# A perceiver kernel on eight cores: quartered query-key weights, a rope in three parts and scores among the key transposes

**Profiler page.** How to read it: one execution, slowest core, us unless ns; L and a number is a source line. 1 busy time by engine, 2 the same in 40 slices (tenths; PEclk the granted TensorE clock), 3 DMA queues, 4 the chain that set the end, 5 groups by cost and what they waited for, 6 DMA issues and landing times.

```text
span 241.4 us, 5186 instructions; the slowest of 8 cores (239.1 to 241.4 us)
## 1 busy us (share of the span) xinstructions
PE 227.0 (94%) x1633; PEld 179.9 (75%) x1638; DVE 140.3 (58%) x328; ACT 98.1 (41%) x183; POOL 128.5 (53%) x121
## 2 busy tenths in 40 slices
PE   6399999999999999999888999998999999999995
PEld 2399696766766666666665999995548579999994
DVE  3306686654559555785487674444657868734432
ACT  2005547845545444332351524536403132453340
POOL 3707692659689799840666505886704200035540
PEclk9659999999999999999999999999999999999999
DMA  6999992002999994000000003799990000087000
GB/s 96 249 330 261 375 285 87 0 3 79 287 314 307 328 301 181 0 3 0 0 3 3 3 1 130 271 344 301 312 324 21 0 1 3 4 292 295 3 0 23
DMA packets 7030, 35.12 MB, mean 145 GB/s; under 512 B 1180, under 2 KB 1756, under 8 KB 4764
## 3 DMA queue, kind: packets, MB, share of 16 engines
q1 hardware_dynamic: 7004, 34.80, 45.3%
HBM read 34.66 MB, written 0.13 MB: 144 GB/s over the span
## 4 chain that ended last, share of the span: by engine, by line
PE 83%; DVE 5%; DMA 4%; issue 4%; ACT 2%; POOL 1%; SPq 0%; DVEq 0%; ACTq 0%; POOLq 0%
PE bank L1285 22%; PE bank L530 10%; PE bank L1311 9%; PE bank L478 6%; PE bank L497 5%; PE bank L503 5%; PE bank L398 4%; DMA la_wqr<-in_wqr 4%; PE bank L370 2%; PE bank L97 2%; PE bank L410 2%; PE bank L468 2%; PE bank L562 1%; PE bank L1015 1%; PE bank L105 1%
## 5 line engine op out<-in xcount | busy, mean ns | idle before, releaser
L1334 POOL TENSOR_TENSOR down_low<-ring,down_high 128x1024 fp32r<-128x1024 f32 (+1 forms) x14 | 32.5, 2332 | 43.7 <-ACT down_high L1326 42.2
L753 DVE TENSOR_REDUCE la_nm<-bank 128x1 f32<-128x400 f32 x64 | 35.9, 572 | 22.6 <-PE bank L478 21.0
L1285 PE MATMUL bank<-xT,ring 128*128 128x128 f32 (+1 forms) x408 | 47.8, 275 | 0.0
L1285 PEld LDWEIGHTS bank<-xT,ring 128*128 128x128 f32 (+1 forms) x408 | 46.6, 191 | 0.1
L716 ACT ACTIVATE la_PT<-bank 128x512 f32<-128x512 f32 x48 | 26.8, 597 | 21.0 <-PE bank L503 19.3
L798 POOL TENSOR_TENSOR la_PS<-la_PS,la_PT 128x1024 f32<-128x1024 f32 x12 | 28.5, 2375 | 8.8 <-ACT la_PT L716 7.9
L478 PE MATMUL bank<-la_KThi,la_Q 128*128 128x400 f32 x64 | 23.3, 387 | 0.6 <-ACT la_KThi L703 0.4
L530 PE MATMUL bank<-la_PT,la_KV 128*64 128x256 f32 x192 | 23.8, 386 | 0.0
L497 PE MATMUL bank<-la_Q,la_KThi 128*128 128x512 f32 (+1 forms) x52 | 21.0, 407 | 0.0
L97 PE MATMUL bank<-idle 128*128 128x512 bf16 x71 | 18.8, 405 | 2.2 <-DVE idle L732 1.9
L503 PE MATMUL bank<-la_Q,la_KTlo 128*128 128x512 f32 (+1 forms) x52 | 20.5, 397 | 0.1
(11 more groups left out here) (245 smaller groups left out, 419.9 us busy)
## 6 DMA issues: line engine op xcount, KB each, us to landing
ring<-in_f_stream SPq DMA_DIRECT2D x13, 1536.0 KB, 12.6
la_wo<-in_woT SPq DMA_DIRECT2D x1, 2048.0 KB, 24.1
la_wkcq<-in_wkcq SPq DMA_DIRECT2D x2, 768.0 KB, 10.8
ring<-in_f_stream SPq DMA_DIRECT2D x1, 1152.0 KB, 8.5
la_wq<-in_wq SPq DMA_DIRECT2D x2, 512.0 KB, 10.4
la_wq<-in_wq SPq DMA_DIRECT2D x1, 1024.0 KB, 17.8
la_wqr<-in_wqr SPq DMA_DIRECT2D x2, 384.0 KB, 12.0
la_raw<-in_ctx SPq DMA_DIRECT2D x2, 384.0 KB
```

The lines of the kernel that those rows point to most:

```text
L753: dve.tensor_reduce(self.nm[:, k, c:c + 1], self.psS[i % 2][:, 0:min(b, KEYS) - a], AX.X, ALU.max).then_inc(self.s_mx, 1)
L1285: last = pe.matmul(bank[g % 2][0:rows, i * P:(i + 1) * P], self.weight(g, i, k, c, rows), xT[:, c, :], start=(c == 0), stop=(c == HC - 1))
L1334: pool.tensor_tensor(self.ring.low[n % 3][:, 0:tiles, :], self.ring.down(n)[:, 0:tiles, :], self.ring.high[n % 3][:, 0:tiles, :].bitcast(F ...
```

**Starting point.**

- time, median of 3: 243.21 us (242.62 to 243.35)
- the profiled execution: 242.97 us, span of its slowest core (core 4) 241.4 us
- spans of cores 0 to 7: 239.1, 240.2, 239.3, 240.5, 241.4, 239.3, 239.2, 240.8 us
- mean granted clock of cores 0 to 7: 1.000, 0.986, 0.986, 0.986, 0.977, 0.984, 0.986, 0.986
- granted clock of core 4 at 0-6, 6-12, 12-18, 18-24, 24-30 us: 1.00, 0.69, 0.50, 0.95, 1.00
- the same of core 0: 1.00 throughout
- busy share of core 4: PE, DVE, ACT, POOL: 94%, 58%, 41%, 53%
- busy share of the DMA engines of core 4 at 6-12, 12-18, 18-24 us: 0.97, 1.05, 1.01

**Task.**

```python
q_hk = (hidden_q @ Wq.T).reshape(b, s, H, K)              # hidden_q = layernorm(x); H = 16, K = 128
q_big = jnp.einsum('bshk,hkq->bshq', q_hk, w_kc_q)
kv_rope = kv_c * cos[None] + _rotate_half(kv_c) * sin[None]  # kv_c: latents, 1601 x 64
q_r = jnp.einsum('bshq,hqr->bhsr', q_big, W_qr)
k_r = jnp.einsum('bld,hdr->bhlr', kv_rope, W_kr)
scores = jnp.einsum('bhsr,bhlr->bhsl', q_r, k_r)
attn = jax.nn.softmax(scores, axis=-1)
ctx_c = jnp.einsum('bhsl,bld->bhsd', attn, kv_rope)
ctx_lat = jnp.einsum('bhsd,hkd->bhsk', ctx_c, w_kc_kv)
out = ctx_lat.reshape(b, s, H * K) @ Wo.T
...
x = x + _L0_xattn_ref(_layernorm(x, axis=-1), ctx_512, ...)
x = x + _L0_attn_ref(...)
x = x + _L0_ffn_ref(...)
x = x + _L1_xattn_ref(...)
x = x + _L1_attn_ref(...)
x = x + _L1_ffn_ref(...)
```

**Change tried.** The query-key weights are stored in four parts instead of two; the first two are loaded first, each with its own semaphore, the last two together. SyncE waits for GpSimd's constants only ahead of the first latents. VectorE's part of the rope of batch 0 becomes two parts of four tiles, with the low part of the first queries between them; the low part of the second queries follows the maximum of the second score. TensorE begins with 16 warming products instead of 10, multiplies the first quarter of the weights ahead of the transposes of the normalised tokens, and runs four warming products ahead of the first key transposes. Only the first group of keys is transposed ahead of the first score, the second behind the first score, the last two behind the second. The pieces of the second half start behind the third score, so four of them instead of two follow the sixteenth.

```diff
--- before.py
+++ after.py
@@ -262,10 +262,10 @@
         self.t2 = sb(first, "t2", [DK, HEADS, 2, DC])
         self.qT = sb(first, "qT", [DK, HEADS, TOK])
         self.wq = sb(first, "wq", [P, 2, HC, PAIRS * DK])
-        self.wkcq = sb(first, "wkcq", [CC, 2, 2, PAIRS, DK])
-        self.wqr = sb(first, "wqr", [CC, 2, 2, PAIRS, RR])
-
-        self.s_aw, self.s_ctx_in = ([sem(f"{n}{i}") for i in range(2)] for n in ("aw", "ctx_in"))
+        self.wkcq = sb(first, "wkcq", [CC, 4, 2, 4, DK])
+        self.wqr = sb(first, "wqr", [CC, 4, 2, 4, RR])
+
+        self.s_aw, self.s_ctx_in = [sem(f"aw{i}") for i in range(3)], [sem(f"ctx_in{i}") for i in range(2)]
         self.s_wq = [sem(f"wq{n}") for n in range(3)]
         self.s_wkr, self.s_prod = ([sem(f"{n}{i}") for i in range(2)] for n in ("wkr", "prod"))
         self.s_rope = [sem(f"rope{i}") for i in range(3)]
@@ -296,23 +296,30 @@
 
     def loads(self, sp):
         src = self.core.src
-        sp.wait_ge(self.core.s_const, 1)
         def latents(b):
 
             sp.dma_start(self.raw[b][:, 0:KT - 1, :],
                          src["ctx"][b, 0:(KT - 1) * P, :].rearrange("(p t) d -> p t d", t=KT - 1)).then_inc(self.s_ctx_in[b], 16)
             sp.dma_start(self.raw[b][0:KLAST, KT - 1, :], src["ctx"][b, (KT - 1) * P:KEYS, :]).then_inc(self.s_ctx_in[b], 16)
-        sp.dma_start(self.wkcq[:, 0], src["wkcq"][0]).then_inc(self.s_aw[0], 16)
-        sp.dma_start(self.wqr[:, 0], src["wqr"][0]).then_inc(self.s_aw[0], 16)
-        for n in range(2):
+        def key_query(q):
+
+            sp.dma_start(self.wkcq[:, q], src["wkcq"][q]).then_inc(self.s_aw[min(q, 2)], 16)
+            sp.dma_start(self.wqr[:, q], src["wqr"][q]).then_inc(self.s_aw[min(q, 2)], 16)
+
+        def query(n):
 
             cols = slice(4 * n * DK, (4 * n + 4) * DK)
             sp.dma_start(self.wq[:, 0, :, cols], src["wq"][0][:, :, cols]).then_inc(self.s_wq[n], 16)
+        for q in (0, 1):
+            key_query(q)
+        for n in range(2):
+            query(n)
         sp.dma_start(self.wkr[:, 0:4], src["wkr"][0]).then_inc(self.s_wkr[0], 16)
         sp.dma_start(self.table[:], src["rope_table"]).then_inc(self.s_ctx_in[0], 16)
+        sp.wait_ge(self.core.s_const, 1)
         latents(0)
-        sp.dma_start(self.wkcq[:, 1], src["wkcq"][1]).then_inc(self.s_aw[1], 16)
-        sp.dma_start(self.wqr[:, 1], src["wqr"][1]).then_inc(self.s_aw[1], 16)
+        for q in (2, 3):
+            key_query(q)
         sp.dma_start(self.wkr[:, 4:8], src["wkr"][1]).then_inc(self.s_wkr[1], 16)
         sp.dma_start(self.wq[:, 1], src["wq"][1]).then_inc(self.s_wq[2], 16)
         latents(1)
@@ -329,20 +336,20 @@
 
     def rope(self, eng, part):
 
-        b, t0, t1 = ((0, 0, 8), (0, 8, KT), (1, 0, KT))[part]
+        b, t0, t1 = ((0, 0, 4), (0, 4, 8), (0, 8, KT), (1, 0, KT))[part]
         half, n = DC // 2, t1 - t0
         raw, prod, table = (t[:, t0:t1] for t in (self.raw[b], self.prod[b].rearrange("p i t d -> p t i d"), self.table))
         pairs = lambda x: x.rearrange("p t (i two) -> p t i two", two=2)
         freq = lambda which, i0, k: table[:, :, which, i0:i0 + k].unsqueeze(3).broadcast_to([P, n, k, 2])
         eng.wait_ge(self.s_ctx_in[b], 32 if b else 48)
-        done = self.s_prod[min(part, 1)]
+        done = self.s_prod[part // 2]
         eng.tensor_tensor(pairs(prod[:, :, 0, :]), pairs(raw[:, :, :]), freq(0, 0, half), ALU.mult).then_inc(done, 1)
         for to, at, i0 in ((0, half, 0), (half, 0, half // 2)):
             eng.tensor_tensor(pairs(prod[:, :, 1, to:to + half]), pairs(raw[:, :, at:at + half]),
                               freq(1, i0, half // 2), ALU.mult).then_inc(done, 1)
-        eng.wait_ge(done, 6 if part == 2 else 3)
+        eng.wait_ge(done, 3 * (part % 2) + 3)
         both = lambda i: prod[:, :, i, :].unsqueeze(2).broadcast_to([P, n, 2, DC])
-        eng.tensor_tensor(self.KV[b][:, t0:t1, :, :], both(0), both(1), ALU.add).then_inc(self.s_rope[part], 1)
+        eng.tensor_tensor(self.KV[b][:, t0:t1, :, :], both(0), both(1), ALU.add).then_inc(self.s_rope[max(part - 1, 0)], 1)
 
     def key_round(self, b, g):
         kts = range(4 * g, min(4 * g + 4, KT))
@@ -363,12 +370,13 @@
 
     def project_weights(self, pe, hg, j):
 
-        if j == 0:
-            pe.wait_ge(self.s_aw[hg], 32)
+        q, i = 2 * hg + j // 2, 2 * (j % 2)
+        if j % 2 == 0:
+            pe.wait_ge(self.s_aw[min(q, 2)], 64 if q >= 2 else 32)
         for cc in range(2):
             for k in range(2):
                 last = pe.matmul(self.bank_at[hg][64 * k:64 * k + 64, j * P:(j + 1) * P],
-                                 self.wqr[:, hg, cc, 2 * j + k, :], self.wkcq[:, hg, cc, 2 * j + k, :],
+                                 self.wqr[:, q, cc, i + k, :], self.wkcq[:, q, cc, i + k, :],
                                  start=(cc == 0), stop=(cc == 1))
         if j == 3:
             last.then_inc(self.s_at, 1)
@@ -391,6 +399,9 @@
         h = 4 * n + i
         if i == 0:
             pe.wait_ge(self.s_wq[min(n, 2)], 16)
+            if n == 2:
+
+                pe.wait_ge(self.s_Qlo, 2)
             if n == 3:
 
                 pe.wait_ge(self.s_kraw, 4)
@@ -414,10 +425,12 @@
 
     def weights_tensor(self, pe, norm, norm_banks):
         pe.wait_ge(self.core.s_idle, 1)
-        self.core.keep_warm(pe, self.bank_q[0], 10)
+        self.core.keep_warm(pe, self.bank_q[0], 16)
+        for j in range(2):
+            self.project_weights(pe, 0, j)
         pe.wait_ge(self.core.s_ident, 1)
         norm.tensor(pe, norm_banks)
-        for j in range(4):
+        for j in range(2, 4):
             self.project_weights(pe, 0, j)
         norm.wait_out(pe)
         for i in range(4):
@@ -426,29 +439,36 @@
             self.key_weights(pe, 0, part)
         for i in range(4):
             self.heads_queries(pe, 1, i, norm.xT)
-        for n in range(2):
-            for part in range(2):
-                self.latent_queries(pe, n, part)
-        for g in range(4):
-            self.keys_tensor(pe, 0, g)
+        for part in range(2):
+            self.latent_queries(pe, 0, part)
+        for part in range(2):
+            self.latent_queries(pe, 1, part)
+        self.core.keep_warm(pe, self.psS[0], 4)
+        self.keys_tensor(pe, 0, 0)
 
         pe.wait_ge(self.s_ones, 2)
-        pe.wait_ge(self.s_Qlo, 2)
+        pe.wait_ge(self.s_Qlo, 1)
         pieces = ([(self.project_weights, 1, j) for j in range(4)] + [(self.heads_queries, 2, i, norm.xT) for i in range(4)]
                   + [(self.key_weights, 1, part) for part in range(2)] + [(self.heads_queries, 3, i, norm.xT) for i in range(4)]
                   + [(self.latent_queries, n, part) for n in (2, 3) for part in range(2)])
         for i in range(16):
             if i < 4:
                 pe.wait_ge(self.s_khi, i + 1)
+            if i == 8:
+                pe.wait_ge(self.s_Qlo, 2)
             self.score(pe, 0, i)
-            step, *args = pieces[i]
+            if i < 2:
+                for g in ((1,), (2, 3))[i]:
+                    self.keys_tensor(pe, 0, g)
+                continue
+            step, *args = pieces[i - 2]
             step(pe, *args)
-        for step, *args in pieces[16:]:
+        for step, *args in pieces[14:]:
             step(pe, *args)
 
     def keys_tensor(self, pe, b, g):
 
-        pe.wait_ge(self.s_rope[2 if b else g // 2], 1)
+        pe.wait_ge(self.s_rope[2 if b else g // 2], 2 if g == 1 and not b else 1)
         if b and g:
             pe.wait_ge(self.s_klo, 4 * b + g)
         for kt in self.key_round(b, g)[0]:
@@ -737,8 +757,8 @@
         norm.vector(dve, link)
         norm.out_vector(dve, norm_banks)
         self.rope(dve, 0)
-        for n in range(2):
-            self.queries_low(dve, n)
+        self.queries_low(dve, 0)
+        self.rope(dve, 1)
 
     def keys_vector(self, dve, b, g):
         _, c0, n = self.key_round(b, g)
@@ -810,6 +830,8 @@
     def vector(self, dve, link):
         for i in range(16):
             self.maximum(dve, 0, i)
+            if i == 1:
+                self.queries_low(dve, 1)
         self.negative_maxima(dve, 0)
         for n in (2, 3):
             self.queries_low(dve, n)
@@ -856,7 +878,7 @@
         pool.wait_ge(self.s_ones, 2)
 
     def parts_gpsimd(self, pool):
-        self.rope(pool, 1)
+        self.rope(pool, 2)
         pool.wait_ge(self.s_rope[1], 1)
         for g in range(4):
             _, c0, n = self.key_round(0, g)
@@ -865,7 +887,7 @@
                                self.KThi[0][0:64, c0:c0 + n].bitcast(F32), ALU.subtract).then_inc(self.s_klo, 1)
 
         pool.wait_ge(self.s_klo, 4)
-        self.rope(pool, 2)
+        self.rope(pool, 3)
 
     def gpsimd(self, pool, link):
         for u in range(self.UNITS - 1):
@@ -1947,9 +1969,9 @@
 
     import numpy as np
     d = {"rope_table": rope_table()}
-    halves = lambda w: w.reshape(w.shape[0], w.shape[1], 2, PAIRS, w.shape[3]).transpose(2, 0, 1, 3, 4)
```

(5 more changed lines are left out.)

**Estimate beforehand.** Core 4, the slowest, was taken as bound by TensorE behind a load. The third score 2.5 us sooner, less 1.2 us of work moved later, gave about 1.3 us net gain and 242.0 us, range 240.9 to 243.5.

**Effect.** The edit cost 3.7% of the run time.

The changed kernel takes 251.63 us (250.56 to 253.26) beside 242.92 us before: a ratio of 1.037, 95% interval 1.033 to 1.041, or 8.7 us. The span of the slowest core, now core 1, is 249.1 us; all eight lie between 246.4 and 249.1.

What follows compares the result with a forecast made beforehand.

Steps and rivals of the forecast that it cites:

- TensorE idles less and should keep its clock: Early work on core 4: TensorE starts on half the weights after six more warming products, avoiding 12 to 18 us at half clock.
- A net gain of 1.3 us on the slowest core, which lasts: Core 4: third score 2.5 us sooner, less 1.2 us of work moved later; about 1.3 us kept to the end.
- The third score at 24.5 us: Core 4: nine transposes behind score two put the third score at about 24.5 us instead of 27.01.
- The end of the second part of VectorE's rope: Ahead of score two on core 4: near 22.2 us, 21.51 as before plus 0.7 for the low part ahead.
- two more pieces: Two pieces of work previously between the first scores, 0.59 us each, come later and take back 1.2 us.
- Strongest way to slower: GpSimd's chain, about a microsecond later, 244.1 us: Last two key groups transposed after score two: copies, GpSimd's low key parts and second-batch rope about 1 us later, 244.1 us.
- lasts to the end: Everything behind the change is unchanged and bound by TensorE, so the gain of about 1.3 us should persist.

**Why the prediction was wrong.**

The prediction was 242.0 us, a gain of half a per cent. The kernel became 8.7 us slower.

**The main cause: TensorE's clock, lost in the gaps of the new order.** With the first scores placed between the key transposes, TensorE waits in turn for VectorE's rope, for ScalarE's copy of each group and again for VectorE. It is busy for 1.63 of the 4.3 us from 21.0 to 25.3 us on the slowest core; then the granted clock falls to 0.50, the 1.2 GHz level, and stays there until 38.9 us. In that time a score and its piece of weights take 1.68 us instead of 0.97. With 17 warming products (matmuls whose results are unused) in these gaps and the ones up to the third score, and no other work changed, the clock stayed at 1.00 and the kernel took 245.63 instead of 251.63 us: 6.0 of the 8.7 us. The new order on the old loads took 250.93 us, with the same fall on all eight cores, so the new loads are not needed for it. The Trainium skill, page "TensorE: Matmul & The Clock Gate", Part 1, says that "the default state is throttled, and activity releases the throttle"; the trace agrees on the fall, with 1.00 ahead of the gaps and 0.50 behind them; the release came only after 10.5 us of unbroken work (28.4 to 38.9 us).

**"TensorE idles less and should keep its clock": the step that failed.** It was read from the stretch of half clock that most cores had somewhere between 6 and 18 us before. That stretch did become rarer: the slowest core of the changed kernel has 1.00 from 6 to 24 us, and four cores have a lower clock from 6 to 18 us instead of seven. But idle time was moved, not removed. On the slowest core TensorE is done with the first half of the weights and queries at 19.7 us instead of 23.3, but the latents land hardly sooner (VectorE's rope, which waits for them, begins at 16.6 to 18.4 us over the cores, before at 17.1 to 18.9), so the wait now stands just ahead of the loop of scores. With the changed loads and the old order the clock fell on the three cores where this wait was longest, 2.4 to 2.5 us; two of them kept the half clock for about ten microseconds, and the kernel took 248.15 us. With 12 warming products in this wait and the short one behind it, the old order took 243.06 us, 1.000 of before.

**"A net gain of 1.3 us on the slowest core, which lasts": there was little to gain.** A core that had no half clock at all before already had its chain running through the latents and reached the rows of shifts at 35.7 us. With the new loads, the old order and the clock held, the cores reach them at 35.5 to 37.2 us (before: 35.5 to 37.9): the early weights did not pass the bound set by the latents behind them in the same queue. The 0.7 us of the slowest core last up to the final copy of the result (it ends at 238.47 us, before at 239.15), but are not in the time: the store behind that copy took 2.6 to 3.0 us to land on the eight cores, before 1.7 to 2.0. Only the two runs with the new loads and the old order show this longer landing; its cause stays open.

**"The third score at 24.5 us": mis-sized by about 3 us.** It came at 27.75 us, and at 27.31 with the clock held, so most of this is the chain of waits and not the clock. The end of the second part of VectorE's rope was put at 22.2 us and came at 23.69: the first part took 2.6 us (18.20 to 20.81), the second 2.1, although each has half of the tiles that took 3.7 us before (17.82 to 21.51). From there the second score was put 1.0 us on and came 1.6 us on (25.31); the third was put 1.3 us behind it and came 2.4 us behind, 1.8 with the clock held. The wait of a score for ScalarE's copy of the keys, once 0.4 us on the slowest core before, comes three times here, 0.84 us each.

**What is left without the clock.** With the clock held in both, the new order takes 2.6 us more than the old one on the same loads (245.63 and 243.06 us). Up to the rows of shifts it is 2.8 us on the slowest cores of the two (40.07 and 37.24 us). The third score comes 0.8 us later (27.31 and 26.49). Behind it two more pieces are still to be done, 1.2 us, as the prediction had counted; the remaining 0.8 us lie in the scores beside these pieces (0.38 us instead of 0.19) and in the later pieces. How much is due to the warming products themselves, 17 and 12, was not measured apart.

**"Strongest way to slower: GpSimd's chain, about a microsecond later, 244.1 us": it came later by more than that, and was not the cause.** GpSimd began the low key parts at 28.23 us (26.16 before) and its rope of the second batch ended at 39.9 us (37.9). TensorE reached the transposes that need it at 46.15 us, and with the clock held at 40.98 us, when GpSimd had been done since 39.5.

**What held.** The difference at the rows of shifts, 7.3 us, lasts to the end (7.7 us between the spans), since everything behind is unchanged and bound by TensorE.

**What to carry to other kernels.**

Before starting TensorE earlier or dividing its work more finely, ask where the idle time goes: a wait that lies ahead of a load can move to just ahead of a dense stretch, and if the clock falls there, what it costs is the half clock of that stretch, not its own length. Read the granted clock by stretches on all cores, for the waits that open there as much as for those that close. And what may be gained by early work is bounded by a core that never had the delay: here such a core stood in the table before, 2.2 us ahead and bound by the latents.

**What the runs showed of the hardware.**

How long the clock stayed down varied. On the slowest core of the changed kernel TensorE worked without a break from 28.4 us on, with weight loads and matmuls back to back, and the granted clock stayed at 0.50 until 38.9 us, over ten microseconds. On one core of the run with the new loads and the old order it was 0.50 from about 21.0 to 24.4 us only, and back 3 us after TensorE had begun to work again (21.45 us). What made the difference is not shown. No single gap on the way down was long: in the changed kernel the waits between 21.0 and 25.3 us were 0.8 to 1.0 us each, 2.7 us in all, and filling them, with those up to the third score, brought back 6.0 us.

VectorE and GpSimd slowed each other in the rope. The same two products of 128x128 on VectorE took 1.38 us while GpSimd worked on its part, and 0.48 us at 22.42 us, when GpSimd had ended at 22.22. GpSimd's addition at the end of its part ended 1.41 us after VectorE's addition beside it in the changed kernel (22.22 and 20.81 us) and 1.40 us after it before (22.91 and 21.51), though it is recorded with 1.81 and 2.34 us. This fits the first part of the divided rope taking more than half of the time; no run moved GpSimd's part elsewhere to show it. The Trainium skill, page "SBUF — State Buffer", section "SBUF: two separate sides", says that a VectorE operation with two inputs in SBUF and a GpSimd operation that reads SBUF shut each other out from a shared pair of ports for whole instructions; these rows agree.
